# An attention with folded value and output weights, and small-head attentions with two output banks

### What does this kernel compute?

```python
def _L1_xattn_ref(q, kv, x_seqlens, Wq, Wk, Wv, Wo, q_norm_w, k_norm_w):
    qh = (q @ Wq).reshape(b, l, HEADS, HEAD_DIM).transpose(0, 2, 1, 3)      # 16 heads of 64
    kh = (kv @ Wk).reshape(b, s, HEADS, HEAD_DIM).transpose(0, 2, 1, 3)
    vh = (kv @ Wv).reshape(b, s, HEADS, HEAD_DIM).transpose(0, 2, 1, 3)
    qh, kh = rms_norm(qh, q_norm_w), rms_norm(kh, k_norm_w)
    scores = jnp.einsum('bhld,bhsd->bhls', qh, kh) * (1.0 / np.sqrt(HEAD_DIM))
    attn = jax.nn.softmax(jnp.where(mask, scores, NEG_INF), axis=-1)
    o = jnp.einsum('bhls,bhsd->bhld', attn, vh)
    return o.transpose(0, 2, 1, 3).reshape(b, l, HEADS * HEAD_DIM) @ Wo

def _L2_xattn_ref(x_q, x_kv, wq, bq, wk, bk, wv, bv, wo, bo):               # 16 heads of 8
    q, k, v = ...                                                           # projections with bias
    q, k = _rope_interleaved(q), _rope_interleaved(k)
    attn = jax.nn.softmax(jnp.einsum('bqhd,bkhd->bhqk', q, k) / jnp.sqrt(HD), axis=-1)
    ctx = jnp.einsum('bhqk,bkhd->bqhd', attn, v).reshape(b, sq, D)
    return jnp.einsum('bsd,ed->bse', ctx, wo) + bo

def _L3_xattn_ref(values, keys, query, mask, Wo, bo):                       # 16 heads of 8
    ...                                                                     # masked, no projections of q, k, v
    return out @ Wo.T + bo
```

### What does the change do?

In the layer 1 attention the products of value and output weights of each head are computed once (`fold_weights`), as 128x128 matrices in `wvo`. The value projection then gives the context times these matrices (`vo`), 128 values per head instead of 64, laid down by its products in the block layout, and the probabilities, already divided by their sums, are multiplied by it straight into the output bank, accumulated over the two slots of a tile. The turning and projection of the output, the DMAs of the values and the block layout of the keys go away; scores are computed in products of 64x64 on quarters of the array. The order of the slots is rearranged, and the last lag is 8 slots instead of 14.

In the small-head attentions the bank `po` becomes two, used in turn, and the bank `pT` holds half of the transposed probabilities at a time, so that turning is done in two parts; `probT` gets two buffers. The output projection and the residual of a tile come one tile later. In the layer 2 attention the reads of the projections from PSUM move from VectorE to ScalarE, the rotation and the value layout move to GpSimd, and keys are projected three groups ahead instead of two.

```diff
+                def fold_weights():
+                    for h in range(2):
+                        for c in range(C):
+                            for a in range(2):
+                                r = slice(a * HD, (a + 1) * HD)
+                                ins = nc.tensor.matmul(folded[h][a][:, c * D:(c + 1) * D], wvT[r, h * C + c, :],
+                                                       wo[r, h * C + c, :], start=True, stop=True)
+                        ins.then_inc(wvo_done, 1)
...
-                def project_v(g, j):
-                    n, h, tok = U * g + j, j % 2, slice(j // 2 % 2 * P, (j // 2 % 2 + 1) * P)
-                    after(pe, vr_ready, n)
-                    nc.tensor.matmul(proj_v[:, :], cs[:, j // 4, tok], wv[:, h * W:(h + 1) * W], start=True, stop=True)\
-                        .then_inc(v_done, 1)
-
...
+                def project_v(g, j, b):
+                    n, h, at = U * g + j, j % 2, j // 2 % 2 * P + b * SEQ
+                    after(pe, vo_ready, 2 * n + b)
+                    for a in range(2):
+                        ins = nc.tensor.matmul(proj_v[a * SEQ:(a + 1) * SEQ, :], cs[:, j // 4, at:at + SEQ], wvo[:, h, a, :],
+                                               start=True, stop=True)
+                    ins.then_inc(v_done, 1)
...
+                def mask_scores(g, j):
+                    n = U * g + j
+                    after(pe, sub_done, n)
+                    if isinstance(g, int) and n == 0:
+                        pe.wait_ge(mask_ready, count(1))
+                    for a in range(2):
+                        nc.tensor.matmul(by_parity[:, a, 0:C * SEQ], core.ident_bf[:, :],
+                                         bcast(mask[:, bass.ds(4 * g + j // 2, 1), :].rearrange("p one k -> p (one k)"), 1, C),
+                                         start=True, stop=False, skip_group_check=True)
+
                 def scores(g, j):
                     n = U * g + j
                     pe.wait_ge(qT_ready, count(n + 1))
                     pe.wait_ge(kT_ready, count(n + 1))
...
                     for c in range(C):
                         for b in range(2):
-                            q = slice(b * SEQ, (b + 1) * SEQ)
-                            ins = nc.tensor.matmul(score[q, c * P:(c + 1) * P], qT[:, c, q],
-                                                   kb[:, c, b, :, :].rearrange("p a k -> p (a k)"),
-                                                   start=False, stop=True, skip_group_check=True)
+                            for a in range(2):
+                                r, tok, at = slice(a * HD, (a + 1) * HD), slice(b * SEQ, (b + 1) * SEQ), c * SEQ
+                                ins = nc.tensor.matmul(by_parity[tok, a, at:at + SEQ], qT[r, c, tok], kT[r, c, tok],
+                                                       start=False, stop=True, skip_group_check=True)
                     ins.then_inc(score_done, 1)
...
                 def values(g, j):
-                    n = U * g + j
+                    n, h, i = U * g + j, j % 2, j // 2 % 2
                     pe.wait_ge(pT_ready, count(n + 1))
-                    pe.wait_ge(v_loaded[j % 2], 64 * (4 * g + j // 2 + 1))
-                    after(pe, og_ready, n)
+                    pe.wait_ge(vo_ready, count(2 * n + 2))
+                    if j % 4 == 0:
+                        after(pe, res_done, 2 * g + j // 4)
+                    if j % 4 == 2:
+                        after(pe, ns.ready, 2 * g + j // 4)
                     for c in range(C):
                         for b in range(2):
                             q = slice(b * SEQ, (b + 1) * SEQ)
-                            ins = nc.tensor.matmul(po[q, c * P:(c + 1) * P], probT[:, c, q],
-                                                   v2[:, j % 2, b, c, :, :].rearrange("p a e -> p (a e)"),
-                                                   start=True, stop=True)
+                            ins = nc.tensor.matmul(y_tok[q, i * D:(i + 1) * D], probT[:, c, q], vo[:, j % 2, b, c, :],
+                                                   start=(h == 0 and c == 0), stop=(h == 1 and c == C - 1),
+                                                   skip_group_check=True)
                     ins.then_inc(pv_done, 1)
-
...
                 def slot(g, j):
                     if live(g):
...
                     h, i = lagging(g, j, 1)
                     if live(h):
                         turn_q(U * h + i)
...
                     if live(g):
-                        project_v(g, j)
+                        project_k(g, j)
+                    if isinstance(g, int) and g == 0 and j == 0:
+                        fold_weights()
                     h, i = lagging(g, j, 1)
                     if live(h):
                         turn_k(U * h + i)
...
                     h, i = lagging(g, j, 2)
                     if live(h):
                         turn_probs(U * h + i)
-                    h, i = lagging(g, j, 3)
-                    if live(h):
-                        turn_out(U * h + i)
+                    if j % 4 == 0:
+                        h, i = lagging(g, j, 8)
+                        if live(h):
+                            after(pe, ns.ready, 2 * h + i // 4)
+                            norm_tensor(core, nc, pe, ns, 2 * h + i // 4, norm_bank, 2)
                     h, i = lagging(g, j, 1)
                     if live(h):
+                        mask_scores(h, i)
+                        project_v(h, i, 0)
                         scores(h, i)
                     h, i = lagging(g, j, 2)
                     if live(h):
                         values(h, i)
+                    h, i = lagging(g, j, 1)
+                    if live(h):
+                        project_v(h, i, 1)
 
...
                 def copy_kT(n):
                     act.wait_ge(k_turned, count(n + 1))
                     after(act, score_done, n)
-                    for a in range(2):
-                        r = slice(a * HD, (a + 1) * HD)
-                        ins = nc.scalar.activation(kb[r, :, :, a, :],
-                                                   turn1[r, :].rearrange("p (c b k) -> p c b k", c=C, b=2), ACT.Copy,
-                                                   scale=core.col("l1_kw")[r, :])
-                    ins.then_inc(kT_ready, 1)
-
-                def copy_v(g, j):
+                    nc.scalar.activation(kT[:, :, :], turn1[:, :].rearrange("p (c k) -> p c k", c=C), ACT.Copy,
+                                         scale=core.col("l1_kw")).then_inc(kT_ready, 1)
+
+                def copy_v(g, j, b):
                     n = U * g + j
-                    act.wait_ge(v_done, count(n + 1))
-                    if not isinstance(g, int) or n > 1:
-                        act.wait_ge(v_loaded[j % 2], 64 * (4 * g + j // 2))
-                    nc.scalar.activation(vr[:, j % 2, :], proj_v[:, :], ACT.Copy).then_inc(vr_ready, 1)
+                    act.wait_ge(v_done, count(2 * n + b + 1))
+                    after(act, pv_done, n - 1)
+                    nc.scalar.activation(vo[:, j % 2, b, :, :], proj_v[:, :].rearrange("p (c d) -> p c d", c=C), ACT.Copy)\
+                        .then_inc(vo_ready, 1)
 
...
-                def scale_out(n):
-                    dve.wait_ge(pv_done, count(n + 1))
+                def scale_probs(n):
                     dve.wait_ge(inv_done, count(n + 1))
-                    after(dve, o_turned, n)
-                    nc.vector.tensor_tensor(og[:, :, :], heads(po[:, :]), bcast(inv[:, :], 2, HD), ALU.mult)\
-                        .then_inc(og_ready, 1)
+                    nc.vector.tensor_tensor(prob[:, :, :], prob[:, :, :], bcast(inv[:, :], 2, SEQ), ALU.mult)\
+                        .then_inc(prob_ready, 1)
 
                 def add_to_x(pair):
-                    dve.wait_ge(y_turned, count(pair + 1))
+                    dve.wait_ge(pv_done, count(4 * pair + 4))
...
+                def rotate(u, kind):
+                    for i, t in enumerate((by_cos, by_sin)):
+                        blocks = t[:, kind, :].rearrange("p (b k) -> p b k", k=SEQ)
+                        nc.gpsimd.tensor_tensor(blocks, blocks, bcast(core.const(("rope_c", "rope_s")[i]), 1, 2 * G),
+                                                ALU.mult).then_inc(rotated, 1)
+                    pool.wait_ge(rotated, count((u - 2) * 4 + 4) if kind else count((u - 3) * 4 + 6))
+
...
-                def turn_probs(n, t):
-                    pe.wait_ge(exp_done, count(n + 1))
-                    pe.wait_ge(pT_ready, count(n))
-                    for c in range(C):
+                def turn_probs(n, t, part):
+                    if part == 0:
+                        pe.wait_ge(exp_done, count(n + 1))
+                        after(pe, pT_ready, 2 * n)
+                    else:
+                        pe.wait_ge(pT_ready, count(2 * n + 1))
+                    for c in range(HC):
```

(100 more changed lines are left out.)

387 lines of the change are left out of this document (177 added, 210 removed), and 2 rows, old and new, of the table _at.

### What did one profiled run look like?

How to read it: one execution, slowest core, us unless ns; L and a number is a source line. 1 busy time by engine, 2 the same in 40 slices (tenths; PEclk the granted TensorE clock), 3 DMA queues, 4 the chain that set the end, 5 groups by cost and what they waited for, 6 DMA issues and landing times. The chain is left out here.

```text
span 2258.3 us, 39842 instructions
## 1 busy us (share of the span) xinstructions
PE 1974.6 (87%) x13315; PEld 1117.7 (49%) x13315; DVE 1605.5 (71%) x3311; ACT 827.6 (37%) x1471; POOL 613.5 (27%) x849
## 2 busy tenths in 40 slices
PE   4659999999999879999999989968878999978855
PEld 2634444444444436666666654435553444435531
DVE  4767877877777757777767757757864666657768
ACT  3622112112201116666666653313332222224445
POOL 4541111201210125555455535432210000022201
PEclk8559999999999989999999999989988999999966
DMA  4403203203203231111111110000003442400001
GB/s 109 155 4 76 58 20 75 57 19 75 57 20 74 58 127 36 34 36 33 33 33 33 34 25 0 1 10 13 13 6 92 106 116 59 116 10 16 10 1 37
DMA packets 129710, 106.41 MB, mean 47 GB/s; under 512 B 93352, under 2 KB 111656, under 8 KB 125104
## 3 DMA queue, kind: packets, MB, share of 16 engines
q1 hardware_dynamic: 129584, 104.83, 18.9%
HBM read 80.85 MB, written 2.97 MB: 37 GB/s over the span
## 5 line engine op out<-in xcount | busy, mean ns | idle before, releaser
L1021 PE MATMUL l0f_acc<-l0f_z,w_all 128*128 128x512 f32 x512 | 228.7, 608 | 15.0 <-DVE l0f_z L1229 15.0
L916 POOL TENSOR_TENSOR l0f_v<-l0f_val,l0f_top 64x256 f32<-64x256 f32 x128 | 78.4, 612 | 488.1 <-DVE l0f_val L1191 479.5
L970 PE MATMUL l0f_work<-w_all,l0f_xs 128*128 128x512 f32 x384 | 183.5, 600 | 15.3 <-DVE l0f_val L1186 14.6
L1021 PEld LDWEIGHTS l0f_acc<-l0f_z,w_all 128*128 128x128 f32 x512 | 99.1, 195 | 144.0 <-issue 123.6
L241 POOL TENSOR_SCALAR var_eps<-mean_var 128x4 f32<-128x4 f32 (+1 forms) x64 | 14.6, 229 | 453.9 <-DVE mean_var L225 452.0
L1191 DVE COPY_PREDICATED l0f_val<-l0f_oh,l0f_work 128x512 f32<-128x512 int32 x160 | 116.7, 729 | 23.7 <-PE l0f_work L970 7.5
L2789 DVE TENSOR_TENSOR l2f_hu<-l2f_act_g,l2f_pu 128x512 f32<-128x512 f32 x104 | 71.1, 684 | 68.1 <-ACT l2f_act_g L2715 66.8
L1687 DVE TENSOR_REDUCE l1x_ms_k<-l1x_sq_k 128x8 f32<-128x512 f32 x64 | 43.9, 686 | 103.2 <-ACT l1x_sq_k L1573 103.2
L2715 ACT ACTIVATE l2f_act_g<-l2f_pg 128x512 f32<-128x512 f32 x104 | 61.5, 594 | 149.4 <-PE l2f_pu L2656 137.5
L2664 PE MATMUL l2f_acc<-l2f_hid,w_all 128*128 128x512 f32 x208 | 107.4, 598 | 10.0 <-DVE l2f_hid L2795 10.0
L970 PEld LDWEIGHTS l0f_work<-w_all,l0f_xs 128*128 128x128 f32 x384 | 66.1, 189 | 88.2 <-issue 31.3
(11 more groups left out here) (392 smaller groups left out, 4635.3 us busy)
## 6 DMA issues: line engine op xcount, KB each, us to landing
l0f_first_mask<-onehots SPq DMA_DIRECT2D x32, 512.0 KB, 5.7
w_all<-onehots SPq DMA_DIRECT2D x32, 512.0 KB, 11.8
l1x_v<-l1x_vr SPq DMA_DIRECT2D x256, 64.0 KB, 2.1
w_all<-combination SPq DMA_DIRECT2D x40, 256.0 KB, 5.1
w_all<-in_weights SPq DMA_DIRECT2D x1, 4640.0 KB, 17.0
l0x_m_b<-running_max SPq DMA_DIRECT2D x16, 256.0 KB, 4.5
w_all<-combination SPq DMA_DIRECT2D x16, 224.0 KB, 4.4
w_all<-combination SPq DMA_DIRECT2D x16, 192.0 KB, 4.1
```

What stands on the lines that cost most here:

```text
L916: nc.gpsimd.tensor_tensor(v2[a * SEQ:(a + 1) * SEQ, t % 2, b, :, :], val[r, t % 2, :, :].rearrange("p (c a) k -> p c a k", a=2)[:, :, a, : ...
L970: nc.tensor.matmul(value_banks[e % 3][:, :], xs[:, t * P:(t + 1) * P], ve[:, e, :], start=True, stop=True).then_inc(ve_done, 1)
L1021: nc.tensor.matmul(acc[:, :], oe[:, n % E, n // E, :], z[:, n % Z, :], start=(n == 0), stop=(n == C * E - 1)).then_inc(acc_done, 1)
```

### How long did it take before?

| what | value |
|---|---|
| time, median of 3 runs | 2257.86 us |
| profiled execution, own time | 2260.06 us |
| span of the profiled execution | 2258.3 us |
| TensorE (PE) busy | 1974.6 us, 87% |
| VectorE (DVE) busy | 1605.5 us, 71% |
| ScalarE (ACT) busy | 827.6 us, 37% |
| GpSimd (POOL) busy | 613.5 us, 27% |
| mean granted TensorE clock | 0.931 |

### What did the forecast say?

TensorE, at full clock, was taken to limit the layer 1 attention and to be a 146 us floor in layer 2. Terms 27 + 8 - 3 + 15 + 23 = 70 us less gave 2188 us, range 2145 to 2235.

### What happened to the run time?

Faster: a run takes 3.2% less time than it did.

The changed kernel takes 2187.57 us, the median of 4 runs (2186.36 to 2189.33); the kernel before took 2259.2 us on the same chip. The ratio is 0.9679, with a 95% interval of 0.9666 to 0.9693: about 72 us faster.

What follows compares the result with a forecast made beforehand.

Steps and rivals of the forecast that it cites:

- layer 1 (32 us net): Layer 1 attention: 27 us less over 64 slots, 8 us less from the shorter lag, 3 us back for folding weights.
- layer 2 (15 us): Layer 2 attention: 15 us less, VectorE losing rotation and value copies while TensorE's 146 us stay a floor.
- the terms given for a slot of layer 1: Per slot: 0.87, 0.45 and 0.1 us leave; value products add 0.95 us, scores 0.1 us; net about 0.4 us less.
- matmuls on different parts of the array run side by side: Layer 1 value products: four 64-wide ones overlap, taking about 1.8 us a slot, 0.95 us more than one full product.
- the named way to a slower kernel: Layer 1: value products don't run side by side, 109 us more, near 2297 us; chance of slower by over 0.5% 0.07.
- The small score products: Layer 1 attention: scores become sixteen short matmuls, about 0.1 us more a slot.
- only TensorE's own work counts: Layer 1 attention: TensorE is the limit, at full clock without long waits; net about 0.4 us a slot less.
- The ramp and the tail of layer 1: Layer 1 ends: last lag shrinking from 14 slots to 8 saves 8 us; folding the weights gives about 3 us back.
- TensorE's 146 us stay a floor: Layer 2 attention: TensorE's busy time limits the gain to 15 us, although VectorE loses work to ScalarE and GpSimd.
- Layer 3: Layer 3 attention: two banks cut the chain between tiles, 23 us less, down to about 142 us.
- The chain was the one named: Small-head attentions: one bank chained a tile's values to the residual of the tile before; two banks cut that.
- waits hidden in TensorE's busy time: Layer 3 attention: TensorE's busy time holds waits inside groups, hence the expected 23 us less.

### Why was the prediction right, and where two of its terms were not?

The forecast was 2188 us, the measured time 2187.57 us. So close a hit is partly luck: it was a sum of terms, of which layer 1 (32 us net) was 8 us too large and layer 2 (15 us) 11 us too small. Besides, the terms given for a slot of layer 1 add up to 0.37 us, or 24 us in 64 slots, and not to the 27 us that went into the sum.

**The main cause.** Of the 72 us, 24 lie in the layer 1 attention, 26 in that of layer 2 and 22 in that of layer 3. With the small-head half alone the kernel took 2211.1 us, with the layer 1 half alone 2240.1 us, against 2259 to 2262 us before. In layer 3 the cause is the second output bank together with the deferred output: with one bank and the old order of the output a tile took 4.87 us, as before the change, against 4.04 us. In layer 2 it is above all that VectorE no longer reads and rotates the projections: with that work back on VectorE a tile took 5.40 us against 4.67 us changed and 5.71 us before; with one bank and the old order 5.00 us. In layer 1 it is TensorE's smaller work: by the mask products a slot went from 7.91 us to 7.61 us.

**That matmuls on different parts of the array run side by side** was the step on which the layer 1 forecast hung, and it held. A pair of 64-wide products of 512 columns took 0.95 to 1.01 us, one full product 0.87 us; in turn they would have taken 1.74 us, and the whole kernel about 100 us more, which was the named way to a slower kernel. The four products of a slot took 1.96 us, 0.15 us more than the 1.8 us forecast. The Trainium skill, page "TensorE: Matmul & The Clock Gate", section "Measured speedup vs the span model", gives the span of packed matmuls as that of one matmul plus about 4 ns per further tile; here the surplus was 80 to 140 ns a pair, and 30 ns in the run with the old form of the scores behind the pair, so the trace agrees in kind but not in size.

**The small score products** were forecast at 0.1 us a slot more, a term for which the prediction gives no row. They were a small gain: their own stretch took 0.62 us where the old form took 0.92 us, and with the old form put back TensorE's work grew by 0.1 us a slot, since the products beside the scores got shorter by part of the difference. At the rate of the full product (0.87 us for two instructions of 512 columns) the 32 instructions of 64 columns would take 1.74 us in turn. So they too ran side by side, on quarters of the array. The Trainium skill, page "TensorEngine Tiling (Array Packing)", section "Instruction Overhead", gives each matmul about 60 cycles of overhead, an estimated 25 ns at 2.4 GHz; the trace has 19 ns for each instruction, two of which make a product, so for instructions side by side that figure is not a lower bound here.

**Layer 1: "only TensorE's own work counts"** was true of the kernel before and no longer true of the changed one. TensorE's slot of 7.91 us could have shrunk to 7.00 us, far more than the 0.4 us forecast, and would have given 57 us over 63 slots. The two largest parts of what the forecast had wrong are the scores (0.1 us less and not 0.1 us more), and a pause that stood before the change between turning the probabilities and turning the scaled result:

```profile
1104.17 0.60 PE L1466 MATMUL l1x_turn<-consts,l1x_prob 128*128 128x128 f32 x4
1104.99 0.63 PE L1489 MATMUL l1x_turn<-consts,l1x_og 128*128 128x128 f32 x4 [0.22 <-issue]
```

Their starts lie 0.82 us apart where four such products take 0.44 us, and the excess was 0.24 us a slot in the mean. It went away with the turning. But only 19 us came, since the slot stopped at 7.61 us. There the chain of the normalisation takes over: squares on ScalarE, their sums on VectorE, the reciprocal root on GpSimd (1.64 us for the queries, then 1.64 us for the keys), the normalisation, and only then may the next projection overwrite its bank. With the root left out and a product in its place the kernel took 2147.0 us and the slot 7.00 us, and the trace lists no wait of TensorE in the middle of the stage. With the chain merely started earlier, by moving calls and leaving all the work in, the kernel took 2168.6 us and the slot 7.35 us. With the old form of the scores put back, 0.1 us a slot more for TensorE, it took 2189.1 us, no measurable change; that fits, but is too small a dose to prove it. The forecast summed removed and added work and didn't ask which chain stands 0.3 us behind the limit (7.91 against 7.61 us) that is lowered.

**The ramp and the tail of layer 1** were forecast, without rows, at 8 us less for the shorter lag and 3 us more for folding the weights. From the last mask to the next stage it took 18.4 us before and 14.2 us after, so 4 us less; the start cost nothing, 12.6 us before and 12.0 us after. The lag in slots said little, since the slots of the tail are nearly empty.

**Layer 2: "TensorE's 146 us stay a floor"** failed. The 146 us were the busy time in a window of 170 us that left out the last 20 us of the stage. From the first scores to the last residual TensorE was busy 161 us of 190 us before and 153 us of 164 us after, for the same number of instructions. So busy time isn't a fixed amount of work: it holds slower stretches of the clock, whose mean in that stage rose from 0.93 to 0.96, and, since the ends of matmuls are modelled, perhaps waits between the parts of a matmul group. Tiles went from 5.71 to 4.67 us, 32 us in all. A longer start takes back 6 us: the first residual came 32.0 us after the first projection before and 38.3 us after. The work ahead of the loop isn't the reason, since the first scores start 19.3 us after the first projection in both. About 2 us lie between the first probabilities and the first values, which now come after both halves of the turning and a half of the next tile's. About 4 us lie between the first values and their residual, which now comes a tile later. The forecast had 15 us net; it was 26.

**Layer 3** was forecast at 23 us less and gave 22. The chain was the one named: a tile's values had to wait for the residual of the tile before in the same bank. The reason given for its size, waits hidden in TensorE's busy time, was the smaller part: its busy time in that stage fell by 4 us (141.4 to 137.1 us), its idle time by 18 us. Two banks are only half of it; one bank with the residual still deferred, in both small-head attentions, cost some 155 us against the changed kernel (ratio 1.0364 against 0.9679), at tiles of 7.31 us in layer 3.

**The keys three groups ahead** had no term in the forecast. Their lead is partly spare: key transfers held back by two tiles cost nothing (2182.7 us), by three tiles 39 us (2227.6 us), of which 28.7 us are waits and most of the rest goes with a granted clock of 0.86 instead of 0.96 in that stage. What projecting them two groups ahead would cost in the changed kernel stays open.

### What carries over to other kernels?

When work is taken from the engine that limits a loop, look for the chain that stands just behind it: the wait lists of the other engines name it (here VectorE's waits for GpSimd's root). The test that settled it was to leave the suspected link out and see 40 us go. Adding work to the engine that used to limit is a weaker test: read from the trace how much the slot really gained, because neighbours can give part of it back (0.1 us here instead of the 0.3 us expected), and compare that with the noise. Once the limit has moved, the order of the instructions on the other engines is worth more than further savings on the first: moving a few calls on four engines gave another 19 us, to 2168.6 us. A deferred consumer needs its second buffer: with one bank it was worse (2345.3 us) than the old order with one bank (2218.1 us). A second bank without the deferral was not run. Before a busy time is called a floor, check that its window covers the whole stage, and at which clock it was taken.

### What did the runs show of the hardware that I had not expected?

- Thirty-two matmul instructions of 64x64x64 in fp32 on quarters of the array took 0.62 us, less than thirty-two of 128x64 with 18 columns, which took 1.04 us by the distance of starts.
- With one bank and the deferred residual, TensorE waited up to 1.6 us at two places of a tile, and its granted clock in the layer 3 attention was 0.73 in the mean where it had been 0.97. The same eight score products took up to 1.98 us instead of 1.09 us. The stage took 246 us instead of 143 us, but the waits listed for TensorE are only 50 us; its busy time grew by 59 us.
- Waits of up to 5.2 us for six transfers, 28.7 us in all, went with a granted clock of 0.86 instead of 0.96 in the layer 2 attention, and the stage got 39.6 us longer.
- A reciprocal root by power on GpSimd took 1.64 us for 8 elements in each of 128 partitions, a product of the same shape 0.20 us.
